# A hybrid transformer stack: the first layer's norm from combined row statistics, and the second feed-forward product laid out by tokens

**Profile.** How to read it: one execution, slowest core, us unless ns; L and a number is a source line. 1 busy time by engine, 2 the same in 40 slices (tenths; PEclk the granted TensorE clock), 3 DMA queues, 4 the chain that set the end, 5 groups by cost and what they waited for, 6 DMA issues and landing times. The chain is left out here.

```text
span 3049.0 us, 59797 instructions; the slowest of 8 cores (3025.2 to 3049.0 us)
## 1 busy us (share of the span) xinstructions
PE 2683.5 (88%) x24176; PEld 1422.5 (47%) x24176; DVE 849.4 (28%) x1767; ACT 1708.3 (56%) x1916; POOL 229.1 (8%) x175
## 2 busy tenths in 40 slices
PE   0799967659999997899999959999997899999947
PEld 0467633245555554544444435555554454444423
DVE  3333355852222220410100252222220320100248
ACT  4321225659999999542032048999999453023034
POOL 1100002200000000001000100000000001101113
PEclk9999978879999999999999979999999999999979
DMA  9900012232111101146756721211101045755842
GB/s 216 70 2 2 2 29 63 104 39 33 26 23 26 26 12 29 18 66 69 73 77 72 70 32 29 33 23 25 24 18 29 1 83 70 76 75 70 108 120 104
DMA packets 268460, 157.74 MB, mean 52 GB/s; under 512 B 212512, under 2 KB 249632, under 8 KB 268064
## 3 DMA queue, kind: packets, MB, share of 16 engines
q0 software_dynamic: 242864, 92.28, 28.7%
q1 hardware_dynamic: 25328, 61.63, 6.5%
HBM read 214.71 MB, written 18.88 MB: 77 GB/s over the span
## 5 line engine op out<-in xcount | busy, mean ns | idle before, releaser
L1358 ACT ACTIVATE XTMPF<-cpsS_l,cNEGC 128x1024 bf16<-128x1024 f32 x1024 | 1043.5, 1148 | 4.6 <-PE cpsS_l L1317 3.5
L1502 PE MATMUL dpsH_l<-XNFM,WBUF 128*128 128x512 bf16 x2048 | 442.7, 379 | 3.5 <-PEq L1075 3.5
L1301 PE MATMUL cpsV_l<-cVB_l,XTMPF 128*128 128x65 bf16 x8192 | 416.7, 195 | 1.7 <-ACT XTMPF L1358 1.7
L1301 PEld LDWEIGHTS cpsV_l<-cVB_l,XTMPF 128*128 128x128 bf16 x8192 | 300.8, 98 | 219.1 <-issue 219.1
L1252 PE MATMUL cpsp_l<-XNFM,WBUF 128*128 128x512 bf16 x1024 | 309.9, 383 | 16.7 <-DMA WBUF<-bwq 16.7
L1502 PEld LDWEIGHTS dpsH_l<-XNFM,WBUF 128*128 128x128 bf16 x2048 | 200.2, 98 | 244.6 <-issue 3.9
L1529 ACT ACTIVATE BIG<-dpsH_l,cB1C 128x512 bf16<-128x512 f32 x128 | 87.8, 687 | 367.4 <-PE dpsH_l L1502 367.4
L1562 DVE COPY SOFT<-dpsH_l 128x512 f32<-128x512 f32 x64 | 44.3, 692 | 824.6 <-PE dpsH_l L1515 819.3
L1515 PE MATMUL dpsH_l<-BIG,WBUF 128*128 128x512 bf16 x1024 | 231.4, 379 | 4.1 <-ACT cHID_l L1529 4.1
L1515 PE MATMUL dpsH_l<-cHID_l,WBUF 128*128 128x512 bf16 x1024 | 231.5, 379 | 0.0
L1316 PE MATMUL cpsS_l<-cQAB_l,cKAB_l 64*128 64x512 bf16 x512 | 196.9, 385 | 18.9 <-ACT XTMPF L1358 18.6
(11 more groups left out here) (265 smaller groups left out, 2959.7 us busy)
## 6 DMA issues: line engine op xcount, KB each, us to landing
WBUF<-bw POOLq DMA_DIRECT2D x64, 1024.0 KB, 11.4
X<-x SPq DMA_DIRECT2D x4, 2048.0 KB, 18.8
spill<-X SPq DMA_DIRECT2D x16, 512.0 KB, 2.6
cKBA_l<-cKAB_l SPq DMA_DIRECT2D x32, 256.0 KB, 3.7
XTMPF<-spill SPq DMA_DIRECT2D x16, 512.0 KB, 4.3
y<-X SPq DMA_DIRECT2D x16, 512.0 KB, 2.6
XNFM<-fw SPq DMA_DIRECT2D x4, 1024.0 KB, 17.2
BIG<-wqkv POOLq DMA_DIRECT2D x16, 256.0 KB, 26.8
```

Source lines behind the costliest of these rows:

```text
L1301: m = t.matmul(psV[i // 4][:, (i % 4) * 65:(i % 4 + 1) * 65], ut(s)[:, i * 128:(i + 1) * 128], VB[h // 2 % 2][:, (h % 2) * 1040 + kb * 65: ...
L1358: sc.activation(out=ut(s), in_=psS[s % 2][:, :], func=AF.Exp, bias=CNEGC[:, c:c + 1], scale=0.125).then_inc(sem["exp"].h)
L1502: m = t.matmul(psH[k % 4][:, :], WBUF[:, o:o + 128], fm(c, half * 1024 + tg * 512, 512), start=(c == 0), stop=(c == NCH - 1))
```

**Old kernel.**

| what | value |
| --- | --- |
| time, median of 3 runs | 3050.66 us (3049.17 to 3191.06) |
| the profiled execution, its own time | 3050.54 us |
| its span, slowest core (core 4) | 3049.0 us; the cores lie at 3025.2 to 3049.0 us |
| TensorE matmul | 2683.5 us busy, 88% |
| ScalarE | 1708.3 us busy, 56% |
| VectorE | 849.4 us busy, 28% |
| GpSimd | 229.1 us busy, 8% |
| mean granted TensorE clock | 0.958 on core 4 |
| 600 to 620 us, the stretch ahead of and in `pc0` | TensorE 0.00 us busy, VectorE 18.40, ScalarE 15.72 |
| 740 to 760 us, first layer's attention | TensorE 20.00 us busy, ScalarE 19.99, VectorE 3.65, GpSimd 2.63 |
| 560 to 600 us, end of `pb` | four GpSimd operations, 9.45 us busy in all |

**Reference program.**

```python
def _layer(x, ...):                       # twice, x is [2048, 1024]
    xl = _ln(x, ln1_g, ln1_b)             # (x - mean) / sqrt(var + 1e-05) * g + b
    ...                                   # q, k, v, rotary, softmax attention
    x = x + att @ wo
    xl2 = _ln(x, ln2_g, ln2_b)
    hid = xl2 @ w1 + b1                   # [2048, 4096]
    hid = hid * jax.nn.sigmoid(1.702 * hid)
    return x + hid @ w2                   # [2048, 1024]

x = x + attn_a(layernorm(x), ...)
x = x + ffn(layernorm(x), ...)
x = x + attn_b(layernorm(x), ...)         # the change acts in here
x = x + ffn(layernorm(x), ...)
```

**Modification.** Three things are changed.

1. `pc0` no longer writes the normalised rows. With m and v a row's mean and variance and i its inverse deviation, the sums at hand give the inverse deviation of the normalised row as a small computation on 16 columns, and X stays as it is; `pc1` of the first layer applies the combined scale and offset.
2. The normalised rows are still wanted as the residual stream; GpSimd writes them during the first layer's attention, behind the issue of the second group of weights.
3. The second product takes a tile of 128 tokens of the hidden activation as the stationary operand and 512 columns of w2 as the moving one, so that it comes out by tokens. It is summed over four slices of w2 in eight PSUM banks, one for each token tile, and VectorE adds it to X with the row sum. The copies and transposes are gone. Squares follow each row. The spilled rows of the second layer are added to X at the start of `pc5`.

```diff
+    ZS = sb("ZS", [128, 32], F32, stC)
     with nc.Block("pc0") as block:
...
+            v.tensor_copy(out=ZS[:, 0:16], in_=sixteen(SM_INV))
+            v.tensor_copy(out=ZS[:, 16:32], in_=sixteen(SM_NMI))
+            v.scalar_tensor_tensor(out=sixteen(SM_MM), in0=sixteen(SM_SUM), scalar=1.0 / 1024.0, in1=sixteen(SM_SUM),
+                                   op0=ALU.mult, op1=ALU.mult)
...
+            v.reciprocal(out=sixteen(SM_VAR), in_=sixteen(SM_MM))
+            v.drain()
+            v.scalar_tensor_tensor(out=sixteen(SM_INV), in0=sixteen(SM_VAR), scalar=1024.0, in1=ZS[:, 0:16],
+                                   op0=ALU.mult, op1=ALU.mult)
+            v.scalar_tensor_tensor(out=sixteen(SM_NMI), in0=sixteen(SM_VAR), scalar=1024.0, in1=ZS[:, 16:32],
+                                   op0=ALU.mult, op1=ALU.mult).then_inc(sem["z"].h)
+
         @block.scalar
         def _(s):
-            ln_squares(s, XTMPF[:, 0:1024], lambda tt: sem["z"].at(tt + 1))
-            ln_sqrt(s)
-
-        @block.vector
-        def _(v):
-            for tt in range(NTT):
-                if tt % 4 == 0:
-                    v.wait_ge(*SPL[tt // 4].dma(4))
-                v.scalar_tensor_tensor(out=xrow(tt), in0=xrow(tt), scalar=cols(SM_INV + tt),
-                                       in1=cols(SM_NMI + tt).broadcast_to([128, 1024]), op0=ALU.mult, op1=ALU.add,
-                                       accum_out=cols(SM_SUM + tt)).then_inc(sem["z"].h)
-            v.wait_ge(*sem["z"].at(NTT))
-            ln_dve(v, True)
+            s.wait_ge(*sem["z"].at(1))
+            s.activation(out=SM[:, SM_MM:SM_MM + 16], in_=SM[:, SM_VAR:SM_VAR + 16], func=AF.Sqrt,
+                         bias=CZCOL[:, 1:2]).then_inc(sem["z"].h)
@@ ff_load @@
-                og = n % 16 - 8
-                g.dma_start(out=dst.rearrange("p (c n) -> p c n", c=32),
-                            in_=by_chunk(bw2[l])[:, :, og * 128:(og + 1) * 128]).then_inc(wab[n % 2].h, 16)
+                og, k = (n % 16 - 8) // 4, n % 4
+                g.dma_start(out=dst.rearrange("p (c n) -> p c n", c=NCH),
+                            in_=by_chunk(bw2[l])[:, 8 * k:8 * k + 8, og * 512:(og + 1) * 512]).then_inc(wab[n % 2].h, 16)
@@ pc23, gpsimd @@
+                    if hg == 1 and l == 0:
+                        for tt in range(NTT):
+                            if tt % 4 == 0:
+                                g.wait_ge(*SPL[tt // 4].dma(4))
+                            g.tensor_scalar(out=xrow(tt), in0=xrow(tt), scalar1=ZS[:, tt:tt + 1],
+                                            scalar2=ZS[:, 16 + tt:17 + tt], op0=ALU.mult, op1=ALU.add)
@@ pc5 @@
+        psF = [ps("dpsF%d" % i + L, [128, 512], F32, st) for i in range(8)]
...
+        def acc(i):
+            return psF[(i + 4) % 8]
...
@@ pc5, tensor @@
-                def turn(k):
-                    t.wait_ge(*sem["w2c"].at(k + 1))
-                    if k >= 2:
-                        t.wait_ge(*sem["w2a"].at(k - 1))
-                    for i in range(4):
-                        m = t.transpose(psF[k % 2][:, i * 128:(i + 1) * 128],
-                                        SOFT2[:, (k % 2) * 512 + i * 128:(k % 2) * 512 + (i + 1) * 128], IDF[:, :])
-                    m.then_inc(sem["w2t"].h)
+                def token_rows(half, og, k, i):
+
+                    n = 16 * half + 8 + 4 * og + k
+                    if i == 0:
+                        t.wait_ge(*wab[n % 2].dma(n // 2 + 1))
+                        t.wait_ge(*sem["hg"].at(64 * half + 16 * (k + 1)))
+                    if k == 0 and og == 1:
+                        t.wait_ge(*sem["res"].at(16 * half + i + 1))
+                    elif k == 0 and i == 4:
+                        t.wait_ge(*sem["hg"].at(64 * half + 64))
+                    for c in range(NCH):
+                        m = t.matmul(acc(i)[:, :], hid(8 * k + c, i * 128, 128),
+                                     WBUF[:, (n % 2) * 4096 + c * 512:(n % 2) * 4096 + (c + 1) * 512],
+                                     start=(k == 0 and c == 0), stop=(k == 3 and c == NCH - 1))
+                    m.then_inc(sem["w2"].h)
...
+                    for og in range(2):
+                        for k in range(4):
+                            for i in range(8):
+                                token_rows(half, og, k, i)
@@ pc5, scalar @@
-                ln_squares(s, JUNKF[:, :], lambda tt: sem["res"].at(tt + 1))
+                    for i in range(8):
+                        tt = 8 * half + i
+                        s.wait_ge(*sem["res"].at(16 * half + 8 + i + 1))
+                        if tt:
+                            s.wait_ge(*sem["stat"].at(tt))
+                        s.activation(out=JUNKF[:, :], in_=xrow(tt), func=AF.Square,
+                                     accum_out=cols(SM_SQ + tt)).then_inc(sem["stat"].h)
                 ln_sqrt(s)
@@ pc5, vector @@
+                if l == 1:
+                    for tt in range(NTT):
                         v.wait_ge(*rds[tt % 2].dma(tt // 2 + 1))
-                        v.scalar_tensor_tensor(out=xrow(tt), in0=XTMPF[:, (tt % 2) * 1024:(tt % 2 + 1) * 1024], scalar=1.0,
-                                               in1=xrow(tt), op0=ALU.mult, op1=ALU.add,
-                                               accum_out=cols(SM_SUM + tt)).then_inc(sem["res"].h)
+                        v.tensor_tensor(out=xrow(tt), in0=XTMPF[:, (tt % 2) * 1024:(tt % 2 + 1) * 1024], in1=xrow(tt),
+                                        op=ALU.add).then_inc(sem["spa"].h)
+                    v.wait_ge(*sem["spa"].at(NTT))
                 for half in range(2):
-                    for og in range(8):
-                        for tg in range(2):
-                            k = 16 * half + og * 2 + tg
-                            v.wait_ge(*sem["w2"].at(k + 1))
-                            if k >= 2:
-                                v.wait_ge(*sem["w2t"].at(k - 1))
-                            v.tensor_copy(out=SOFT2[:, (k % 2) * 512:(k % 2 + 1) * 512], in_=psH[k % 4][:, :]
-                                          ).then_inc(sem["w2c"].h)
-                            if k % 16:
-                                add(v, k - 1)
-                        if half:
-                            final(og)
-                    add(v, 16 * half + 15)
-                v.wait_ge(*sem["w2a"].at(32))
-                for tt in range(8, NTT):
-                    final(tt)
-                v.wait_ge(*sem["res"].at(NTT))
+                    for og in range(2):
+                        for i in range(8):
+                            tt = 8 * half + i
+                            v.wait_ge(*sem["w2"].at(8 * (8 * half + 4 * og + 3) + i + 1))
+                            v.scalar_tensor_tensor(out=xhalf(tt, og), in0=acc(i)[:, :], scalar=1.0, in1=xhalf(tt, og),
+                                                   op0=ALU.mult, op1=ALU.add, accum_out=cols(SM_A + 2 * tt + og)
+                                                   ).then_inc(sem["res"].h)
+                v.wait_ge(*sem["res"].at(32))
+                v.tensor_tensor(out=SM[:, SM_SUM:SM_SUM + 16], in0=SM[:, SM_A:SM_A + 32:2],
+                                in1=SM[:, SM_A + 1:SM_A + 32:2], op=ALU.add).then_inc(sem["res"].h)
+                v.wait_ge(*sem["res"].at(33))
                 ln_dve(v, True)
```

More of the change, by code:

```diff
@@ L170, in build @@
         "wq", "wqt", "wqe", "wqs", "wql", "wsl", "fbd", "xf", "am", "r1", "bb", "sc", "spl0", "spl1", "spl2", "spl3", "z", "evs",
-        "par", "bv", "swp", "sc_s", "exp", "pv", "pvc", "pvt", "pvn", "wo", "h", "hg", "w2", "w2c", "w2t",
-        "w2a", "rda", "rdb", "out")}
+        "par", "bv", "swp", "sc_s", "exp", "pv", "pvc", "pvt", "pvn", "wo", "h", "hg", "w2", "spa", "rda",
+        "rdb", "out")}
     def close(**counts):
@@ L1045, in _ @@
             sp.dma_start(out=T2K[:, :], in_=c_t2).then_inc(sem["consts"].h, 16)
+        @block.vector
+        def _(v):
+            sixteen = lambda c: SM[:, c:c + 16]
+            v.tensor_copy(out=ZS[:, 0:16], in_=sixteen(SM_INV))
[3 more added lines that the diff above has]
+            v.drain()
+            v.tensor_tensor(out=sixteen(SM_VAR), in0=sixteen(SM_SQ), in1=sixteen(SM_MM), op=ALU.subtract)
+            v.drain()
+            v.tensor_tensor(out=sixteen(SM_MM), in0=sixteen(SM_VAR), in1=ZS[:, 0:16], op=ALU.mult)
+            v.drain()
+            v.scalar_tensor_tensor(out=sixteen(SM_VAR), in0=sixteen(SM_MM), scalar=1024.0, in1=ZS[:, 0:16],
+                                   op0=ALU.mult, op1=ALU.mult).then_inc(sem["z"].h)
+            v.wait_ge(*sem["z"].at(2))
+            v.reciprocal(out=sixteen(SM_VAR), in_=sixteen(SM_MM))
+            v.drain()
+            v.scalar_tensor_tensor(out=sixteen(SM_INV), in0=sixteen(SM_VAR), scalar=1024.0, in1=ZS[:, 0:16],
+                                   op0=ALU.mult, op1=ALU.mult)
```

(43 more changed lines are left out.)

**Predicted.** Barriers part the stages, so VectorE sets `pc0`, TensorE `pc5` and VectorE the end of `pc5`; 17 + 25 + 3 + 11 + 23 = 79 us gained, up to 10 us possibly lost, giving 2972 us, between 2955 and 2995.

**After the run.** Change in run time: -2.8%.

The changed kernel takes 2961.64 us (median of 6 runs, 2959.81 at the least) against 3049.91 us before. The ratio of the times is 0.9717, 95% interval 0.9700 to 0.9734: 2.8% faster, about 86 us. In some executions the cores of one die or of both show a lower granted TensorE clock (0.81 on four cores of one of the six) and take longer, and those are left out of every ratio here.

The account below looks back on a forecast made before the run.

Parts of the forecast that it names:

- The five terms of the sum: Gains forecast for `pc0`, `pc5`'s transposes, hidden-block waits and the two layers' ends: 17 + 25 + 3 + 11 + 23 = 79 us.
- The first norm: `pc0`: sixteen row operations (about 20.7 us) and the last square go, about 4 us of small operations stay; 17 us gained.
- the give-back: Next norm after `pc0`: its parameters queue behind the table's load, which gives back about 3 us of the gain.
- GpSimd's rows: First layer's attention: rows of about 2.4 us each, 38 us in all, beside ScalarE and TensorE; counted as costing nothing.
- The transposes: `pc5`: 32 matmuls take 7.31 us with turns, 6.92 us without; over 64 blocks the transposes' part is 25 us.
- The waits for the last hidden blocks: `pc5`: the four waits for the last hidden blocks shrink, 3 us gained.
- The ends behind the last matmul: End of `pc5`: turn, add and eight row sums go, 11 us in layer one; one eviction replaces 23 us in layer two.
- the last turn that the forecast priced here: First layer's `pc5` end: a turn counted with an add and eight row sums as going, 11 us together.
- The spilled rows: Start of the second layer's `pc5`: spill reads, now together, may delay weight slices; up to 10 us lost in bad cases.
- The way to a slower kernel: `pc5`: w2 slices landing in 17 us against 13.8 stall TensorE, evictions slow; about 3070 us; chance of slower 0.02.

**Why the prediction was right.**

The forecast was 2972 us, and 2961.6 was measured; the gain is about 86 us by the ratio, where 79 were summed. The main cause is three parts that add up: a stage of row operations between barriers taken off the path (21 us), float32 transposes taken out of the stream of matmuls (27 us for both layers), and row passes behind the last matmul folded into the eviction or moved ahead (29 us for both layers). Each was measured by undoing it alone or doing it alone. The residue of about 9 us no run isolates. The traces show two things of that size that go with the new layout: 2.5 us in each layer that VectorE spent on adds and a row sum between the last copy and the last rows, and 4.1 us of waits for the last hidden blocks.

The five terms of the sum did not come right by cancelling: four came out a little larger than forecast and the last one 1 us smaller. In the traces of one core they are 20.7 + 28 + 4.1 + 12.3 + 22.0 = 87 us; less 4.3 us of new waits for weights that is 83 us, and the core's span fell by 83.4 us.

- The first norm was forecast at 17 us: 20.7 of row operations and 1.1 of a last square that go, about 4 of small operations that stay, and 3 given back by a later arrival of parameters. The forecast doesn't say how 17 comes of these; 20.7 + 1.1 - 3 is 18.8. On each core the stage fell by 20.7 us, from 24.5 to 3.8, and with the stage put back alone the kernel was 22 us slower (ratio 0.9790 against 0.9717). That the first figure of the sum is 20.7 too is chance: the rows took 19.4 us, since one began every 1.21 us though it is recorded with 1.28, and ScalarE's squares ran 3.15 us behind them and not 1.1. The step that failed is the give-back. The wait for parameters was 2.1 to 3.6 us on the eight cores and is 2.1 to 2.9 us. The 1 MB table, issued at 597.3 us, landed 4.7 us later, at 602.0, and the load that is waited for was issued only at 604.2 us, so that it had no table to queue behind.
- GpSimd's rows were forecast to cost nothing, and they do (2958.5 us without them, 2958.7 with them, the latter from the ratio). They take 1193 ns each, not the 2.4 us read from GpSimd's additions of two tensors at the end of `pb`: 18.8 us in all, done 8.5 us before its next weights are issued. VectorE's evictions beside them keep their 750 ns. The Trainium skill, page "SBUF — State Buffer", section "SBUF: two separate sides", says that GpSimd and VectorE block one another when VectorE runs in a two-port mode, or reads two inputs from SBUF beside a GpSimd operation that reads SBUF. By that rule these evictions, with one input in PSUM, are not blocked, and the trace agrees (751 ns beside GpSimd's rows, 750 without them); an operation on two SBUF tensors in their place was not tried.
- The transposes were forecast at 25 us, from 7.31 us a block with them against 6.92 without. With the transposes alone left out of the kernel before, the block took 6.91 us, the stream of matmuls 14.0 us less in each layer and the kernel 27 us less. The term came out a little small because the last turn of the first half stands alone: TensorE waited 0.68 us for the copy and then turned for 0.63 us, and from the half's last copy to the next hidden block it was 3.4 us and is 1.65 us without turns. The other sides of the change in layout, larger rows of w2 in DRAM (170151 packets in place of 268460) and exchanged operands, bring nothing to the stream that could be seen: the pace is the same with the old ones.
- The waits for the last hidden blocks were forecast at 3 us. In the kernel before they were 4.1 us over four places, and in the changed kernel no such wait is listed.
- The ends behind the last matmul were forecast at 11 and 23 us, and they fell by 12.3 and 22.0 us (14.4 to 2.1, and 24.1 to 2.1). With row sums, squares and spilled rows put back behind the product, 29 us come back (2987.7 us), and the ends in that trace are 9.8 and 19.3 us longer. The rest, 2.5 us a layer, is the last two adds and the row sum between them; the last turn that the forecast priced here is no part of it, since with the turns alone left out the first layer's end stayed 14.4 us.
- The spilled rows, read at the start of the second layer's feed-forward, were forecast to cost up to 10 us. TensorE waited 4.3 us for weights on the slowest core, 3.2 us on another and 1.0 us or less on the rest. With the reads spread out the waits were at most 3.0 us, but in two other kernels that read them unspread (one with the first stage put back, one without GpSimd's rows) they were at most 0.9 and 1.6 us. So the loss is under 5 us in every trace and differs between executions, and its cause stays open.
- The way to a slower kernel, slices of w2 that land later than they are used up, did not come. On core 2 they land in 10.7 us in the median (11.5 before) and 12.0 at the most, against the 13.8 us that a slice lasts; only slices of w1 beside the spilled reads came late, with 16.1, 15.5 and 14.3 us to land, and TensorE waited at two places.

The range was set from 2955 to 2995, and the time lies in its lower part, since of the two losses that I had allowed for, 3 us for later parameters and up to 10 us for late weights, the first did not come and the second was 4.3 us.

**What to carry to other kernels.**

Between barriers the end of a stage is priced by its own time line: take the distance from the last matmul's eviction to the first instruction of the next step, and ask which of the row passes in it could ride on the eviction. Transposes between blocks cost what they add to the distance of two blocks (0.40 us for four here), which is less than their own busy time (0.60 us), and that is read from the distance. When the slowest core changes between two profiles, compare each core with itself by stage: `pc0` and the first layer's `pc5` moved by the same 20.7 and 28.7 us on every core, within 0.1 us, while the stretch ahead of them, which the change leaves alone, moved by up to 14 us. Before a wait of a few microseconds is put down to a change, look at how far it differs in other kernels that share the code.

**What the runs showed of the hardware.**

- GpSimd took 1193 ns for a 128 by 1024 float32 row tile with two scalars per partition, and about 2360 ns (median) for adding two such tiles. The Trainium skill, page "GPSIMD Engine Reference", section "3.1 Elementwise — side-by-side cycle accounting", puts the cost per element of `tensor_tensor` down to its two inputs, and the two durations agree with that order.
- VectorE's evictions with a sum (128 by 512 from PSUM, added to X) take 691 ns and a read of the accumulator of about 82 ns, the copy without one 692 ns: the row sum that had cost 1210 ns a row as its own pass costs two such reads, 164 ns a row, on the eviction.
- Slices of w2 in rows of 2 KB instead of 512 B landed in 10.7 us against 11.5 on core 2 (medians; on the other cores 8.2 to 8.9 against 9.9 to 12.3), and GpSimd needed 0.87 us instead of 1.67 us to issue one. With 13.8 us to land in, that brought no time here.
